# One fused layer on 8 cores: who issues the weight loads, when the residual and sum loads start, how many result buffers there are, and how six blocks of matmuls are cut

### What is the reference?

```python
def fp4_quant_dequant(x):                       # blocks of 16 along the last dim
    scale = jnp.max(jnp.abs(xb), axis=-1, keepdims=True) / 6.0
    scale = jnp.maximum(scale, jnp.float32(1e-12))
    xn = xb / scale
    idx = jnp.searchsorted(_MID, jnp.abs(xn))
    q = _GRID[idx] * jnp.sign(xn) * scale
def fp4_linear(x, w):
    return jnp.einsum('bsk,nk->bsn', fp4_quant_dequant(x), fp4_quant_dequant(w))

xn = _layernorm(x, axis=-1)
s = _L0_attn_ref(xn, ...)                       # recurrent mixing, then @ W_o.T
gate = fp4_linear(xn, w_gate)                   # 1024 -> 2816
y = fp4_linear(xn, w_up)                        # 1024 -> 2816
h = jax.nn.silu(gate) * y
g = _silu(fp4_linear(h, w_down))                # 2816 -> 1024
x = x + s * g
```

### What does the change do?

Loads of the jobs from the fourth on (`FIRST_REFILL = NXB`) are issued by ScalarE, each right after its own rounding operations. The s and x loads of the steps from the fifth on wait for the last job's transposes; the first four wait for `rounded >= NJ - 2`. FS grows from 8 to 12 buffers, which lie partly in space that XB leaves free. Two more evacuations stand between the last jobs, and the four sums that stood ahead of the last product stand behind it. The last six of 22 blocks of the first 8 down steps are done as 384 columns, and then as 128 columns, with the wait for the fourth row tile of w_down only ahead of the second.

```diff
-    NSX, NFS = 4, 8
+    NSX, NFS, NOA = 4, 12, 8
...
-    HEADS = {36: (0,), 37: (1, 2), 38: (3, 4), 39: (5, 6), 40: (7, 8), 41: (9,), 42: (10,), 43: (11,)}
-    EVACS = {NJ - 5: 2, NJ - 4: 6}
+    HEADS = {36: (0,), 37: (1, 2), 38: (3, 4), 39: (5, 6), 40: (7, 8), 41: (9,), 42: (10,)}
+    EVACS = {NJ - 5: 2, NJ - 4: 6, NJ - 2: 1, NJ - 1: 1}
+    FIRST_REFILL = NXB
...
         for q in range(NJ):
-            if q + NXB < NJ:
-                load(q + NXB)
             store(q)
-        for k in range(NFS, NSTEP):
+        for k in range(NOA, NSTEP):
             out_store(sp, k)
...
+        pool.wait_ge(rounded, NJ - 2)
         for k in range(NSTEP):
+            if k >= NSX:
+                landed(pool, NJ - 1)
             s_load(k)
             x_load(k)
...
+        def refill(q):
+            if FIRST_REFILL <= q + NXB < NJ:
+                load(act, q + NXB)
...
             rounds(q)
+            refill(q)
+            if q < NUJ + 2:
+                load_head(act, 12 + q - NUJ)
...
-        for j in range(OUT_LEAD):
-            out_store(act, j)
-        for k in range(NFS, NSTEP):
+        j = 0
+        for k in range(k, NSTEP):
+            while k >= NFS and j < min(NOA, k - NFS + OUT_LEAD):
+                out_store(act, j)
+                j += 1
             final_silu(k)
-            if k - NFS + OUT_LEAD < NFS:
-                out_store(act, k - NFS + OUT_LEAD)
...
         act.wait_ge(down_done, k + 1)
         if k >= NFS:
             act.wait_ge(y_out[k % NFS], 16 * (k // NFS))
+        elif k > 8:
+            act.wait_ge(rounded, NJ - 11 + k)
...
-            if q == NJ - 1:
-                for k in range(SUMS_AMID):
-                    final_sum(k)
         products(NJ - 1)
-        for k in range(SUMS_AMID, NSTEP):
+        for k in range(NSTEP):
             final_sum(k)
...
+        landed(pe, d_job(range(3), NF))
+        for k in range(8):
+            down(k, 16, NNC, 0, 384)
         landed(pe, d_job(range(4), NF))
         for k in range(8):
-            down(k, 16, NNC)
+            down(k, 16, NNC, 384, HF)
```

More of the change, by code:

```diff
@@ L966, in build_nc @@
     sL = [sb(f"sL{b}", [128, HF]) for b in range(NSX)]
-    FS = [sb(f"FS{b}", [128, HF]) for b in range(NFS - 3)]
+    FS = [sb(f"FS{b}", [128, HF]) for b in range(5)]
     nc.sbuf_base = base_gap
-    FS += [sb(f"FS{b}", [128, HF]) for b in (NFS - 3, NFS - 2)]
+    FS += [sb(f"FS{b}", [128, HF]) for b in (5, 6)]
     assert nc.sbuf_base <= base_xb
     nc.sbuf_base = base_ht
-    FS.append(sb(f"FS{NFS - 1}", [128, HF]))
+    FS.append(sb("FS7", [128, HF]))
     assert nc.sbuf_base <= base_ht + 2 * 1024
@@ L976, in build_nc @@
     tails.update({b: sb(f"ht{b}", [128, 1024], BF16) for b in (5, 6)})
-    assert nc.sbuf_base <= end_xq
-    nc.sbuf_base = end_xq
+    FS.append(sb("FS8", [128, HF]))
+    assert nc.sbuf_base <= end_m - 2 * (NA + 1024)
+    nc.sbuf_base = end_m - 2 * (NA + 1024)
     heads[5] = sb("hh5", [128, NA], BF16)
@@ L985, in build_nc @@
         heads[i] = sb(f"hh{i}", [128, NA], BF16)
+        FS.append(sb(f"FS{len(FS)}", [128, HF]))
+        assert nc.sbuf_base <= base_xb + 4 * 2048 * ((NJ - 17 + i) % NXB + 1)
+    nc.sbuf_base = base_xb + 4 * 2048 * ((NJ - 1) % NXB)
+    FS.append(sb(f"FS{len(FS)}", [128, HF]))
     def h_block(i, n):
@@ L1037, in out_store, with load @@
                      ).then_inc(y_out[k % NFS], 16)
-    HEADS = {36: (0,), 37: (1, 2), 38: (3, 4), 39: (5, 6), 40: (7, 8), 41: (9,), 42: (10,), 43: (11,)}
-    EVACS = {NJ - 5: 2, NJ - 4: 6}
+    HEADS = {36: (0,), 37: (1, 2), 38: (3, 4), 39: (5, 6), 40: (7, 8), 41: (9,), 42: (10,)}
+    EVACS = {NJ - 5: 2, NJ - 4: 6, NJ - 2: 1, NJ - 1: 1}
+    FIRST_REFILL = NXB
     OUT_LEAD = 3
-    SUMS_AMID = 4
-    def sp_G():
[L1045 to L1057, removed]
+    def load(eng, q):
+        if q >= NXB:
+            eng.wait_ge(rounded, q - NXB + 1)
+        for side, part in enumerate(JOBS[q]):
+            lo = START[q][side]
+            dst = XB[q % NXB][:, lo:lo + width(part)]
+            if part[0] == "w":
+                _, n, g, r = part
+                row = CHUNKS[n][0] + 128 * r
+                eng.dma_start(dst, (wg_h, wu_h)[g].ap()[row:row + 128, :]).then_inc(xb_in[q % NXB], 16)
+            elif part[0] == "d":
+                _, r, c0, w = part
+                eng.dma_start(dst, wd_h.ap()[128 * r:128 * (r + 1), c0:c0 + w]).then_inc(xb_in[q % NXB], 16)
+    def sp_G():
         def store(q):
@@ L1091, in sp_G @@
         sp.wait_ge(k_done, NH)
-        load(0)
-        load(1)
+        load(sp, 0)
+        load(sp, 1)
         sp.wait_ge(v_done, NH)
-        load(2)
+        load(sp, 2)
         sp.wait_ge(r_done, 2 * NCh)
@@ L1240, in act_G @@
                     load_head(act, i)
-            elif u < NU - 1:
-                load_head(act, 11 + u + 3 - NU + 1)
             rounds(q_of_unit[u])
+            refill(q_of_unit[u])
+        load_head(act, 11)
         k = 0
@@ L1333, in vec_G, with down @@
             products(q - 1)
-            if q == NJ - 1:
-                for k in range(SUMS_AMID):
-                    final_sum(k)
         products(NJ - 1)
-        for k in range(SUMS_AMID, NSTEP):
+        for k in range(NSTEP):
             final_sum(k)
     def pe_D():
-        def down(k, n0, n1):
+        def down(k, n0, n1, c0=0, c1=HF):
             q, i = STEPS[k]
@@ L1350, in down @@
             for n in range(n0, n1):
[L1351 to L1354, removed]
+                last = pe.matmul(bank(k)[:, c0:c1], h_block(i, n),
+                                 wdT[:, D * n + HF * q + c0:D * n + HF * q + c1],
+                                 start=(n == 0), stop=(n == NNC - 1 and c1 == HF))
+            if n1 == NNC and c1 == HF:
                 last.then_inc(down_done, 1)
@@ L1381, in build_nc @@
     for b in range(NFS):
-        sp.wait_ge(y_out[b], 16 * (NSTEP // NFS))
+        sp.wait_ge(y_out[b], 16 * len(range(b, NSTEP, NFS)))
     return nc
```

### Where does the old version spend its time?

One profiled execution on the slowest core, in us unless ns is written; L12 is line 12 of the kernel. 1 busy time (PEld: TensorE's weight loads), 2 busy tenths in 40 slices (PEclk: granted clock), 3 DMA queues, 4 the chain that ended last, 5 costly groups with the idle time before them and its releaser, 6 DMA issues.

```text
span 879.5 us, 10989 instructions; the slowest of 8 cores (867.4 to 879.5 us)
## 1 busy us (share of the span) xinstructions
PE 697.2 (79%) x3266; PEld 322.1 (37%) x3266; DVE 766.8 (87%) x610; ACT 593.6 (67%) x526; POOL 316.0 (36%) x301
## 2 busy tenths in 40 slices
PE   0000097999999437999999999999998895998997
PEld 0000033444444113854444444444443342443443
DVE  5899998799999999899999999999999999973552
ACT  5986987888888735777877777786876663721211
POOL 3844001755554401124434434444433431022430
PEclk9999998999999759899999999999999997999999
DMA  9898333975441975966776768787879999989992
GB/s 207 169 237 180 96 96 87 116 97 72 37 37 18 214 249 155 268 138 145 208 174 159 205 164 214 148 212 168 196 190 257 267 219 261 222 191 221 268 373 88
DMA packets 212187, 154.45 MB, mean 176 GB/s; under 512 B 179600, under 2 KB 179600, under 8 KB 212128
## 3 DMA queue, kind: packets, MB, share of 16 engines
q1 hardware_dynamic: 172112, 99.12, 49.5%
q0 software_dynamic: 36560, 43.10, 22.5%
q10 hardware_dynamic: 3456, 11.54, 3.9%
HBM read 90.27 MB, written 34.60 MB: 142 GB/s over the span
## 4 chain that ended last, share of the span: by engine, by line
DVE 49%; issue 21%; PE 13%; DMA 7%; ACT 5%; SPq 2%; POOL 2%; DVEq 1%; ACTq 0%; POOLq 0%
DVE QO L1311 13%; DVE AM L1286 13%; PE P L1351 7%; DVE RA L1298 5%; PE P L627 5%; DVE GA L785 3%; DMA wdT<-QO 3%; DVE WS L800 2%; DVE RH L773 2%; DVE kmax L382 2%; POOL DK L595 2%; DVE SA L1292 2%; DMA xt<-x 1%; DMA xnT<-xnb 1%; PE P L1181 1%
## 5 line engine op out<-in xcount | busy, mean ns | idle before, releaser
L1181 PE MATMUL P<-wT,xqT 128*128 128x512 bf16 (+1 forms) x1536 | 308.6, 363 | 15.4 <-ACT sE L1227 8.1
L1181 PEld LDWEIGHTS P<-wT,xqT 128*128 128x128 bf16 x1536 | 150.7, 99 | 173.2 <-issue 20.7
L1203 ACT ACTIVATE XB<-XB,big 128x2048 f32<-128x2048 uint16 (+2 forms) x56 | 110.5, 1973 | 53.0 <-DVE XB L1303 53.0
L627 PE MATMUL P<-mix_k,wk 128*128 128x512 bf16 x256 | 59.2, 391 | 109.8 <-DVE mix_k L506 109.8
L1351 PE MATMUL P<-wdT,hh 128*128 128x512 bf16 x576 | 130.9, 381 | 14.5 <-DMA wdT<-QO 13.6
L1303 DVE SCALAR_TENSOR_TENSOR XB<-XB,RA 128x2048 f32<-128x2048 f32 (+2 forms) x56 | 126.2, 2254 | 5.7
L1311 DVE SCALAR_TENSOR_TENSOR QO<-QU,SA 128x2048 bf16<-128x2048 bf16 (+2 forms) x56 | 125.8, 2247 | 3.3 <-ACT QU L1208 3.2
L1286 DVE TENSOR_REDUCE AM<-XB 128x128 f32<-128x2048 f32 (+2 forms) x56 | 125.5, 2241 | 0.3 <-DMA XB<-wd 0.3
L1122 POOL TENSOR_TENSOR XB<-GS,sE 128x768 f32<-128x768 f32 x44 | 80.0, 1818 | 117.0 <-DVE QO L1311 117.0
L1208 ACT ACTIVATE QU<-XB,nbig 128x2048 uint16<-128x2048 f32 (+2 forms) x56 | 110.4, 1972 | 8.2
L1351 PEld LDWEIGHTS P<-wdT,hh 128*128 128x128 bf16 x576 | 56.3, 98 | 83.8 <-issue 17.0
(11 more groups left out here) (121 smaller groups left out, 912.2 us busy)
## 6 DMA issues: line engine op xcount, KB each, us to landing
XB<-wg SPq DMA_DIRECT2D x22, 512.0 KB, 4.5
XB<-wu SPq DMA_DIRECT2D x22, 512.0 KB, 4.3
hqT_d<-HT POOLq DMA_DIRECT2D x36, 256.0 KB, 2.9
hh<-hqT_d ACTq DMA_DIRECT2D x16, 576.0 KB, 5.6
xt<-x SPq DMA_DIRECT2D x16, 512.0 KB, 9.5
s_d<-sR POOLq DMA_DIRECT2D x16, 512.0 KB, 6.3
XB<-wd SPq DMA_DIRECT2D x16, 512.0 KB, 5.2
sL<-s_d POOLq DMA_DIRECT2D x32, 256.0 KB, 8.9
```

Source lines behind the costliest of these rows:

```text
L627: last = pe.matmul(ps[:, p_off + 512 * q:p_off + 512 * (q + 1)], wch[w][c % 2][:, 128 * j:128 * (j + 1)], mix[w][:, S * j + t_off + 512 * ...
L1181: last = pe.matmul(ps[:, 1024 * g + w * a:1024 * g + w * (a + 1)], xqT[:, D * (ti + a) + 128 * j:D * (ti + a) + 128 * (j + 1)], wT[n % 3][ ...
L1203: act.activation(XB[q % NXB][:, 0:NW[q]], XB[q % NXB][:, :].bitcast(U16)[:, 1:2 * NW[q]:2], AF.Identity, bias=big[:, 0:1], scale=UP).then_ ...
```

### What were the times without the change?

| | before |
|---|---|
| time, median of 3 runs (lowest to highest) | 880.08 us (877.17 to 897.72) |
| the profiled execution's own time | 880.66 us |
| its span on the slowest core (core 7) | 879.5 us |
| spans of the 8 cores | 867.4 to 879.5 us |
| VectorE busy | 766.8 us (87%) |
| TensorE busy | 697.2 us (79%) |
| ScalarE busy | 593.6 us (67%) |
| GpSimd busy | 316.0 us (36%) |
| moved by DMA | 154.45 MB, mean 176 GB/s |

### Did it help?

The edit cost 4.9% of the run time.

The changed kernel took 930.52 us (median of 4 executions, 916.75 to 950.83) against 878.62 us before. The ratio is 1.0494, with a 95% interval of 1.0361 to 1.0627: it is clearly slower.

A forecast was written before the change was run, and what follows sets the result against it. VectorE was taken to set the pace up to about 780 us, then a TensorE tail. Savings of 5.9 and 3.5 us gave 9.4 off the 879.5 us span, so 870 us was predicted, range 863 to 880.

The forecast's parts named there:

- Loads issued by ScalarE instead of SyncE should change little of the first 700 us, since VectorE is hardly idle there.: Up to 700 us: moving the issue of loads to ScalarE changes little; no time was entered for it in the sum.
- First gap: TensorE's 10.08 us idle up to 743.78: three quarters of 48 matmuls' columns run inside it, 4.8 us remain of 10.7, saving 5.9.
- Second gap: TensorE's 3.48 us idle up to 810.85: last product 6 us sooner, last transpose under 10 us instead of 24.23; 3.5 us go.
- The given-back time of the sums: Sums from the fifth on start near 796; 27 steps at 2.42 us reach 861, just ahead of TensorE's end at about 865.5.
- The sum: Both gaps together: 5.9 + 3.5 = 9.4 us off the span of 879.5 us.
- The named way to the slower side: ScalarE's load issues and waits delay its rounding; VectorE loses 0.3 us in 56 jobs (17 us): 887 us; no separate chance.

### Why was the prediction wrong?

The prediction was 870 us, within 863 to 880, and gave 0.05 to a kernel slower by over 2%. The measured ratio was 1.0494.

**Main cause.** Loads issued by ScalarE no longer wait their turn behind SyncE's transposes. With this part alone, the kernel before took 935.1 us at its fastest instead of 882.9; the whole change without it took 0.9895 times the time before. The whole change with a single wait that restores the order took 868.9 and 870.6 us in its two fastest executions of four. In the kernel before, SyncE's program decided this order without anyone having written it down as a rule: load and transposes stood in one list, so a load was issued only once the transposes ahead of it had been issued. On ScalarE it goes out as soon as its buffer is free, in the places compared while a transpose is still being issued, and both share the same DMA engines. The median landing of the wT transposes rose from 3.2 to 6.4 us between 400 and 700 us, while the loads took longer too (medians of 4.2 to 4.4 us to land before and 5.3 to 5.7 after, over 300 to 720 us).

The Trainium skill ("DMA: Bandwidth & Descriptors", Queues, rings and completion order) says that each DMA engine alternates between the queues that have work, packet by packet, and that SyncE and ScalarE each own a queue on the same 16 engines. The runs agree so far as transposes land later beside loads of the other queue. The second queue as such cost nothing measurable: with the order restored the ratio was 1.0025 (0.9980 to 1.0070).

**How 3 us became 50.** Several in-order programs stand behind a transpose. GpSimd stores h from the transposed tile before it makes the next product, and its wait for wT transposes rose from 46.0 to 135.6 us. The product comes late, overlaps VectorE's operations and makes them longer: the scaling of 128x2048 elements averaged 2472 ns instead of 2292, 9 us over its 50 operations. ScalarE's wait for GpSimd's product ahead of the silu rose from 49.3 to 71.6 us, and the rounding of the next job stands behind that silu; VectorE's wait for the rounded values rose from 3.2 to 28.4 us. Its wait for the loads themselves rose from 0.3 to 9.6 us, of which 7.57 us came in one piece just ahead of the down projection. TensorE, too, reached its first down matmul 57.7 us late, the last 18.23 us of it waiting for wdT. These rows show the links; how much each contributes was not separated.

**"Loads issued by ScalarE instead of SyncE should change little of the first 700 us, since VectorE is hardly idle there."** This is the step that failed: the sum had it at nothing, and it cost over 5%. It asked only whether VectorE waits for the loads (0.3 us in all, before), and not whom the loads would disturb once they start at another moment. VectorE's idle time says that loads have time to spare, and that was a reason to keep them behind the transposes, not to free them.

**First gap, 5.9 us saved.** TensorE had stood idle for 10.08 us ahead of the last six blocks of its first eight down steps, and three quarters of their columns were to run in that time. Right in kind, too small. With the loads back on SyncE, the ninth step began at 746.62 us instead of 755.41, 8.8 us sooner, although the first down matmul came 2.6 us later there. The 48 pieces of 128 columns took 2.7 us (743.94 to 746.62), 0.056 us each and not the estimated 0.1. And the 48 uncut matmuls had taken 11.6 us behind the gap (743.78 to 755.41), not 10.7.

**Second gap, 3.5 us saved.** TensorE had waited 3.48 us for the last transposes, and two things were to end that. One of them did not work. With four sums out of its way the last product was to come 6 us sooner; with the loads back on SyncE it started at 780.35 us instead of 782.59, after a wait of 1.90 us for ScalarE's rounded values, and the last two transposes were issued at 784.7 and 786.7 us, no sooner than before (784.5 and 786.5). The other did: with the s and x loads held back they landed in 5.4 to 5.7 us (before: 19.9 and 24.2; estimated: under 10), and TensorE did not wait there. But coming earlier it met a new wait, 3.58 us at the 16th step for a tile of h whose load took 9.7 us, and then ran its next 18 matmuls in 6.69 instead of 4.05 us at a granted clock of 0.63.

**The given-back time of the sums.** Their start near 796 us was forecast well (796.70 in the run with loads on SyncE). The pace was not: 2.70 us a step, not 2.42, so the last one came at 869.65 us instead of 861. That core ended at 873.9 us, about 2 us later than its last matmul alone would have let it; the next slowest core of that execution ended 12.4 us behind its last matmul, where the cores of the kernel before ended 4.6 to 5.0 us behind theirs. The forecast had the sums cost nothing.

**The sum.** 9.4 us off was forecast. Without the moved loads the measured gain is 0.0105 x 882.9 = 9.3 us. The total agrees by luck: one term was too small, one reason for the other did not work, and a new wait and slower sums took the surplus back. The part that had been set to zero decided the outcome.

**The named way to the slower side** was ScalarE's issue time, 0.3 us in each of 56 jobs, and 887 us. The direction was the right one and the mechanism was not: with small DMAs put in the same places of ScalarE's program the ratio was 0.9983 (0.9956 to 1.0011).

### What carries over to other kernels?

A queue's program is also a schedule of the DMA engines. Before moving transfers to another issuing engine, list what they stood behind in the old program, and keep that order by a semaphore if something on the critical path depends on it; a prefetch with slack should start behind the urgent transfer, not beside it. In the trace, read the landing time of the other transfers and the instruction count in a window, since the busy share of the limiting engine stayed at 96% while it did less work.

### What did the runs show that was not expected?

- A small offset goes with a large difference. In one pair of places, a load was issued 0.67 us instead of 1.48 us behind the start of a transpose's issue, and that transpose landed in 6.1 us instead of 4.1. Both times the two were in flight together, so why the offset matters so much is open.
- In the crowded stretch from 330 to 372 us, the DMA engines were busier after the change (0.93 of the time instead of 0.78) and moved less, 172 GB/s on average instead of 213. The transposes' median landing rose from 6.5 to 11.2 us there. Issuing one of them kept SyncE's queue busy for up to 7.9 us, 3.1 us in the median, where the kernel before had 5.0 and 1.6 us:

```profile
L1074 SPq DMA_TRANSPOSE wT<-QO x8: 1237/3134/7889, 335.7 to 369.7; - x8
...
DMA to landing us min/median/max: 3.3/11.2/21.2
```

(SyncE's transposes into wT in the changed kernel, 330 to 372 us: issue in ns, minimum, median and maximum.)
- The last transposes changed on every core. In the kernel before, the slower of the last two into wdT took 22.0 to 25.2 us to land. With the s and x loads of the later steps held back until those transposes have landed, and the loads of the jobs in their old order, it took at most 7.5 us.
- A short gap can cost TensorE more than its length: behind 3.58 us of idle time, 18 matmuls took 2.6 us longer (6.69 - 4.05) at a granted clock of 0.63. It need not: on another core of the same execution 3.24 us of idle time were followed by 18 matmuls in 4.04 us at a clock of 1.00.
- The releaser named in a row can be wrong. The 3.58 us were put down to a transpose that the program does not wait for at that step; what had just landed was the load of that step's tile.
